# A two-layer graph kernel whose opening runs in another order: aggregation before ranks, row sums beside the first ranks, loads interleaved

## The diff under test

The sync engine's queue issues the first two pieces of x and the first two groups of adj, x0, adj0, x1, adj1; ScalarE issues the rest behind its first mask. GpSimd issues the parameters' loads. TensorE begins with the aggregation of group 0, then totals and row sums of group 0, the same of group 1, and only then ranks of group 0, with the row sums of group 2 between them (`sums`); the aggregation of group 2 is where the loop over groups has it. The matmul that makes `rank_bias` comes after the row sums of group 0. Work on the pieces of x is moved forward on VectorE and ScalarE. A reload of a slot of groups 0 to 2 waits for their row sums, too.

```diff
--- before.py
+++ after.py
@@ -299,23 +299,16 @@
                     sp.dma_start(mask[0:1, n % RING, :, chunks[c]], before[row:row + GROUP, n % RING, :]
                                  ).then_inc(before_in[n % RING], 16)
 
-            def load_parameters():
-                sp.wait_ge(consts, 2)
-                for half in range(2):
-                    rows = halves[half]
-                    sp.dma_start(w1[rows, half, :], w_t[0:F, :]).then_inc(par_in, 16)
-                    sp.dma_start(w2[rows, half, :], w_t[F:2 * F, :]).then_inc(par_in, 16)
-                    sp.dma_start(wn[rows, half, :], weight).then_inc(par_in, 16)
-                    sp.dma_start(bias_col[rows, :], bias.unsqueeze(1)).then_inc(par_in, 16)
-
+            for q in range(2):
+                t0, t1 = pieces[q]
+                sp.dma_start(x_all[:, t0:t1, :], x_t[:, t0:t1, :]).then_inc(x_in[q], 16)
+                sp.dma_start(adj[:, q, :], adj_groups[q]).then_inc(adj_in[q], 16)
             put_before(0)
             put_before(1)
             for n in range(total):
                 s, g = divmod(n, groups)
                 if n + 2 < total:
                     put_before(n + 2)
-                if n == 1:
-                    load_parameters()
 
 
             for q in range(RING):
@@ -396,6 +389,12 @@
             diagonal(merge[:], UNSCALE, 0)
             diagonal(merge[:], UNSCALE / LO_SCALE, -F)
             nc.gpsimd.nop().then_inc(consts, 1)
+            for half in range(2):
+                rows = halves[half]
+                pool.dma_start(w1[rows, half, :], w_t[0:F, :]).then_inc(par_in, 16)
+                pool.dma_start(w2[rows, half, :], w_t[F:2 * F, :]).then_inc(par_in, 16)
+                pool.dma_start(wn[rows, half, :], weight).then_inc(par_in, 16)
+                pool.dma_start(bias_col[rows, :], bias.unsqueeze(1)).then_inc(par_in, 16)
             pool.wait_ge(wmax_part, 1)
             nc.gpsimd.partition_all_reduce(wm[:, 3:4], wm[:, 2:3], P, RMAX).then_inc(wmax_all, 1)
 
@@ -457,16 +456,21 @@
                     pe.wait_ge(neigh_ready, s)
                 for c in range(2):
                     cols = slice(k * STRIP + c * CHUNK, k * STRIP + (c + 1) * CHUNK)
-                    if n < PE_SUMS:
-
-                        ins = nc.tensor.matmul(e1_ps[halves[c], :], ones[:], adj[:, n % SLOTS, cols],
-                                               start=n == 0 and k == 0, stop=True, skip_group_check=True)
-                        if n == PE_SUMS - 1 and k == GROUP - 1 and c == 1:
-                            ins.then_inc(pe_sums_done, 1)
                     ins = nc.tensor.matmul(l0_ps[halves[c], :], h_all[:, place(tau), :], adj[:, n % SLOTS, cols], start=tau == 0,
                                            stop=True, skip_group_check=True)
                 if k == GROUP - 1:
                     ins.then_inc(l0_done, 1)
+
+            def sums(n, k):
+
+                if k == 0:
+                    pe.wait_ge(adj_in[n % SLOTS], 16)
+                for c in range(2):
+                    cols = slice(k * STRIP + c * CHUNK, k * STRIP + (c + 1) * CHUNK)
+                    ins = nc.tensor.matmul(e1_ps[halves[c], :], ones[:], adj[:, n % SLOTS, cols], start=n == 0 and k == 0,
+                                           stop=True, skip_group_check=True)
+                if k == GROUP - 1:
+                    ins.then_inc(pe_sums_done, 1)
 
             def direct(t):
 
@@ -565,25 +569,30 @@
             end_at = {(0, 0): [end_agg], (8, 1): [end_h1t], (8, 3): [end_support], (9, 2): [end_own]}
             early_at = {(12, 1): [end_ht], (13, 1): [end_linear], (15, 2): [end_degree]}
 
-            pe.wait_ge(consts, 1)
             pe.wait_ge(fills, 2)
-            nc.tensor.matmul(e0_ps[:, 0:1], here[:], below[:], start=True, stop=True).then_inc(rank_bias_ps, 1)
-
+            for k in range(GROUP):
+                l0(0, k)
             totals(0)
             for k in range(GROUP):
-                l0(0, k)
+                sums(0, k)
+            pe.wait_ge(consts, 1)
+            nc.tensor.matmul(e0_ps[:, 0:1], here[:], below[:], start=True, stop=True).then_inc(rank_bias_ps, 1)
+            for k in range(GROUP):
+                l0(1, k)
+            totals(1)
+            for k in range(GROUP):
+                sums(1, k)
             for k in range(GROUP):
                 rank(0, k, 0)
                 rank(0, k, 1)
-                l0(1, k)
+                sums(2, k)
                 if k == 1:
-                    totals(1)
+                    totals(2)
             pe.wait_ge(consts, 2)
-            totals(2)
             waiting = []
             for n in range(1, total):
                 s, g = divmod(n, groups)
-                totals_at = 3 if n < PE_SUMS else 2
+                totals_at = 3 if n == 1 else 2
                 for k in range(GROUP):
                     rank(n, k, 0)
                     opens = g == groups - 1 and k == 0
@@ -698,6 +707,8 @@
             def load(n):
 
                 old = n - SLOTS
+                if old < PE_SUMS:
+                    act.wait_ge(pe_sums_done, old + 1)
                 act.wait_ge(zeros_ready, old + 1)
                 act.wait_ge(mask_ready, old + 1)
                 if old >= PE_SUMS:
@@ -784,33 +795,29 @@
             end_at = {(0, 1): [partial_copy], (3, 0): [rank_v_copy], (7, 0): [x1_std], (8, 1): [h1t_copy],
                       (9, 0): [support_hi], (9, 3): [own_copy], (10, 1): [support_lo]}
             early_at = {(12, 3): [ht_copy]}
-            squares_at = {(1, 3): 3, (4, 0): 4}
-            x_std_at = {(3, 0): 3, (5, 0): 4}
-
-            load_x(0)
-            load_x(1)
+            squares_at = {(0, 3): 3, (1, 3): 4}
+            x_std_at = {(1, 1): 3, (2, 1): 4}
+
+            piece_squares(0)
+            piece_std(0)
+            find_zeros(0)
             load_x(2)
-            open_load(0)
+            open_load(2)
             load_x(3)
-            open_load(1)
             load_x(4)
-            open_load(2)
             open_load(3)
-
-            piece_squares(0)
             piece_squares(1)
-            piece_std(0)
             piece_std(1)
-            find_zeros(0)
+            find_zeros(1)
             act.wait_ge(biases_ready, 2)
             fetch_before(0)
+            fetch_before(1)
             piece_squares(2)
-            find_zeros(1)
+            find_zeros(2)
             piece_std(2)
-            find_zeros(2)
             for n in range(total):
                 s, g = divmod(n, groups)
-                fetch_at = (3, 1) if n < PE_SUMS else (2, 1)
+                fetch_at = (3, 1) if n < 2 else (2, 1)
                 if g == groups - 1:
                     neigh_copy(s)
                 if not is_direct(n) and stored_index(n) >= RING:
@@ -831,8 +838,6 @@
                         load(n + SLOTS)
                     if k == 0 and n and not is_direct(n - 1):
                         store(n - 1)
-                    if n == 0 and k == 1:
-                        fetch_before(1)
                     if (k, 1) == fetch_at and n + 2 < total:
                         fetch_before(n + 2)
                     if s == 0 and (n, k) in squares_at:
@@ -840,7 +845,7 @@
                     if s == 0 and (n, k) in x_std_at:
                         piece_std(x_std_at[n, k])
                     if (n, k) == (PE_SUMS, 0):
-                        act.wait_ge(pe_sums_done, 1)
+                        act.wait_ge(pe_sums_done, PE_SUMS)
                         nc.scalar.activation(pe_sums, e1_ps[:], ACT.Copy, scale=1.0 / F).then_inc(pe_sums_ready, 1)
                     if s:
                         for part in end_at.get((g, k), []):
@@ -1108,20 +1113,20 @@
                       9: [residue]}
 
             piece_centre(0)
-            piece_centre(1)
             piece_variance(0)
-            piece_variance(1)
             piece_h(0)
             masks(0)
+            piece_centre(1)
+            piece_variance(1)
+            piece_h(1)
             biases()
-            piece_h(1)
             masks(1)
             piece_centre(2)
             masks(2)
             piece_variance(2)
             piece_h(2)
-            opening = {1: [(piece_centre, 3)], 2: [(piece_variance, 3), (piece_h, 3)], 3: [(piece_centre, 4)],
-                       4: [(piece_variance, 4), (piece_h, 4)]}
+            piece_centre(3)
+            opening = {1: [(piece_variance, 3), (piece_h, 3), (piece_centre, 4)], 2: [(piece_variance, 4), (piece_h, 4)]}
 
             for n in range(1, total):
                 s, g = divmod(n, groups)
```

## What the kernel has to compute

```python
# layer 0
h = relu(layernorm(x))
deg = sum(adj, axis=1, keepdims=True)
x = x + concatenate([h, adj @ h / (deg + 1)], axis=-1) @ W.T
# layer 1
h = relu(layernorm(x))
support = h @ weight
mask = adj != 0
rank = cumsum(mask, axis=1)
k = minimum(rank[:, -1:], 100)
pos = rank - (rank[:, -1:] - k)
w = mask * where(pos > 0, 0.5 ** (k - pos), 0)
x = x + w @ support + bias
```

## Where the time went without the edit

| | |
|---|---|
| median of 3 runs | 1173.1 us (1169.44 to 1176.08) |
| profiled execution, its own time | 1175.99 us |
| its span | 1174.3 us |
| PE busy | 1122.3 us (96%) |
| DVE busy | 984.5 us (84%) |
| ACT busy | 906.0 us (77%) |
| POOL busy | 56.9 us (5%) |
| DMA, mean over the span | 309 GB/s |
| chain that ended last | PE 66%, DVE 18%, ACT 5%, DMA 5%, issue 4% |

### Its profile

The page is one execution under the profiler, slowest core; times in us unless marked ns, Lnnn a source line. Parts: engine busy times, 40 slices in busy tenths (PEclk is TensorE's granted clock), DMA queues, the critical chain, the costliest instruction groups (busy, mean ns, idle before and its releaser), DMA issues.

```text
span 1174.3 us, 18119 instructions
## 1 busy us (share of the span) xinstructions
PE 1122.3 (96%) x7086; PEld 471.5 (40%) x7101; DVE 984.5 (84%) x576; ACT 906.0 (77%) x1154; POOL 56.9 (5%) x76
## 2 busy tenths in 40 slices
PE   4979999999999999999999999999999999999998
PEld 1423343334344434443344344434443444444443
DVE  6399979998998899889878986898679868788876
ACT  2668868887987798879777877797778777797673
POOL 2000000100010001000000000000000000020000
PEclk9989989999999999999999999999999999999999
DMA  8789979998998799879977987697669762878872
GB/s 357 251 274 389 406 286 421 364 394 303 409 361 312 290 410 367 311 294 411 343 267 263 408 311 263 237 400 308 252 226 347 300 223 95 302 264 299 309 257 81
DMA packets 47907, 363.07 MB, mean 309 GB/s; under 512 B 7696, under 2 KB 8720, under 8 KB 31440
## 3 DMA queue, kind: packets, MB, share of 16 engines
q10 hardware_dynamic: 30960, 313.54, 69.7%
q1 hardware_dynamic: 14640, 44.41, 10.7%
q0 software_dynamic: 2224, 3.97, 1.0%
HBM read 315.72 MB, written 45.09 MB: 307 GB/s over the span
## 4 chain that ended last, share of the span: by engine, by line
PE 66%; DVE 18%; ACT 5%; DMA 5%; issue 4%; ACTq 1%; SPq 0%; DVEq 0%
PE l L466 23%; PE rank L444 11%; DVE deg_acc L1001 9%; PE tot L429 7%; DVE mask L987 6%; PE rank L646 5%; PE part L646 5%; PE part L482 4%; PE part L444 3%; DMA codes<-code 2%; ACT w_direct L717 2%; DMA adj<-adj_t 2%; ACT code L722 2%; PE e L503 1%; PE e L528 1%
## 5 line engine op out<-in xcount | busy, mean ns | idle before, releaser
L466 PE MATMUL l<-adj,h_all 128*64 128x512 f32 x2048 | 528.8, 595 | 1.3 <-ACT neigh_t L741 1.3
L1001 DVE TENSOR_TENSOR deg_acc<-deg_acc,adj 128x4096 f32<-128x4096 f32 x117 | 517.0, 4419 | 0.0
L987 DVE TENSOR_SCALAR mask<-adj 128x3072 bf16<-128x3072 f32 x128 | 225.0, 1758 | 113.1 <-PE rank L444 91.0
L717 ACT ACTIVATE w_direct<-rank 128x512 int16<-128x512 f32 x276 | 160.3, 597 | 68.7 <-PE rank L444 64.7
L444 PE MATMUL rank<-mask,here 128*64 128x512 bf16 x944 | 182.5, 386 | 9.6 <-ACT w_direct L717 5.4
L722 ACT ACTIVATE code<-part 128x1024 uint8<-128x1024 f32 x148 | 151.2, 1021 | 42.0 <-PE part L444 40.9
L466 PEld LDWEIGHTS l<-adj,h_all 128*64 128x64 f32 x2048 | 146.5, 138 | 73.4 <-issue 12.9
L695 ACT ACTIVATE mask<-adj 128x1024 bf16<-128x1024 f32 x128 | 134.5, 1051 | 2.7 <-DMA adj<-adj_t 2.7
L722 ACT ACTIVATE code<-rank,rank_bias 128x1024 uint8<-128x1024 f32 (+1 forms) x90 | 93.3, 1038 | 39.6 <-PE rank L444 35.6
L444 PE MATMUL part<-mask,here 128*64 128x512 bf16 x592 | 116.6, 388 | 0.6 <-ACT code L722 0.4
L444 PEld LDWEIGHTS rank<-mask,here 128*64 128x64 bf16 x944 | 53.2, 109 | 159.1 <-ACT code L722 58.4
(11 more groups left out here) (155 smaller groups left out, 869.4 us busy)
## 6 DMA issues: line engine op xcount, KB each, us to landing
adj<-adj_t ACTq DMA_DIRECT2D x128, 2048.0 KB, 9.5
codes<-code ACTq DMA_DIRECT2D x82, 512.0 KB, 11.1
adj<-codes SPq DMA_DIRECT2D x45, 512.0 KB, 4.9
mask<-codes SPq DMA_DIRECT2D x18, 512.0 KB, 5.0
code<-codes SPq DMA_DIRECT2D x10, 512.0 KB, 4.9
deg_acc<-codes SPq DMA_DIRECT2D x9, 512.0 KB, 5.0
mask<-before SPq DMA_DIRECT2D x256, 4.0 KB
adj_v<-rows_t POOLq DMA_DIRECT2D x8, 256.0 KB, 5.8
```

The lines of the kernel that those rows point to most:

```text
L466: ins = nc.tensor.matmul(l0_ps[halves[c], :], h_all[:, place(tau), :], adj[:, n % SLOTS, cols], start=tau == 0, stop=True, skip_group_chec ...
L717: nc.scalar.activation(w_direct[:, k % 2, cols].bitcast(I16), rank_ps[:, cols], ACT.Relu, bias=bias, scale=CODE_UNIT).then_inc(relu_done, 1)
L987: nc.vector.tensor_scalar(mask[:, n % RING, OWN_TILE + 1:, :].rearrange("p k i -> p (k i)"), adj[:, n % SLOTS, (OWN_TILE + 1) * STRIP:], 0 ...
L1001: nc.vector.tensor_tensor(deg_acc[:], deg_acc[:], adj[:, n % SLOTS, :], ALU.add).then_inc(deg_added, 1)
```

## Expected

TensorE, busy for 96% of the span, was taken to bound the kernel. Totals of group 7 starting 16 us earlier, including 5.5 us from the start, less 1.5 us for DMA, made 14.5 us: 1158.5 us, range 1152 to 1169.

## Timing with the edit

The kernel now needs 1.0% less time.

The kernel with the new opening takes 1161.46 us (median of 7 runs, 1159.63 to 1165.28), beside 1175.52 us (1169.44 to 1177.15) for the kernel before in the same comparison. The ratio is 0.9897, with a 95% interval of 0.988 to 0.9914: faster by 0.9 to 1.2%. The span of the profiled execution falls from 1174.3 to 1159.7 us, by 14.6 us.

A forecast was written before the change was run, and what follows sets the result against it.

The forecast's parts named there:

- 32 of the first 81.8 us are idle or slow: TensorE before the totals of group 7: full-speed work is about 49.5 us, the other 32 us idle or slow.
- The start moves from 16.5 to about 11 us: 5.5 us: TensorE's first instruction: starts with group 0's aggregation once its adj lands near 11 us, 5.5 us earlier.
- The totals of group 7 should start near 66 us: TensorE in the first strip: totals of group 7 start near 66 instead of 81.83 us, 16 us earlier.
- The two stalls of ScalarE: Opening, squares and deviation of x's last piece: two stalls of 2 to 3 us replace VectorE's 7.12 us wait.
- I take 1.5 us off for the DMA: First strip: DMA, already full at 406 GB/s after the opening, leaves an earlier stream no slack, costing 1.5 us.
- The strongest way to the other side: First strip: running totals' transfers and code stores queue behind full DMA engines, spending the gain by strip's end; 1172 us.
- The shift should reach the end: After group 7's totals: TensorE is nearly always busy, so the 16 us shift should carry to the kernel's end.
- The sum: Whole kernel: 16 us earlier at group 7's totals, less 1.5 us for the DMA, makes 14.5 us.

## Review

### Why the prediction was right

The prediction added up an earlier start of TensorE (5.5 us) and waits and slow stretches that would go once the last pieces of x were ready earlier, 16 us together up to the totals of group 7, less 1.5 us for full DMA engines behind them. The time was forecast to fall by 14.5 us, to 1158.5 us, within 1152 to 1169. It fell by 14.1 us by the medians, to 1161.5 us (by 12.1 us as the ratio 0.9897 has it). The kernel before was slower in this comparison (1175.5 us) than in the three runs that the forecast started from (1173.1 us), and those 2.4 us are most of the distance between 1158.5 and 1161.5.

**The main cause is the earlier work on the last pieces of x, on VectorE and ScalarE.** With this part alone put into the kernel before, it took 1163.8 us, beside 1174.7: 10.9 us less, ratio 0.9919 (0.9894 to 0.9945). With everything of the change but this part it took 1169.3 us, 5.4 us less than before. With everything but the earlier start of TensorE it took 1164.8 us, no less than with the earlier pieces alone; so the new order of matmuls and loads shows no gain of its own beyond the earlier start. The mechanism is VectorE's order. It waited 7.12 us for a deviation that ScalarE computed late in its own program, and the masks stood behind that wait; TensorE then waited 6.8 us for masks, in gaps of up to 3.13 us. With the work moved forward, VectorE's wait is 0.28 us and TensorE's waits for masks before 84 us are gone.

**"32 of the first 81.8 us are idle or slow."** Right, and the slow part matters. After the first gap of 3.13 us the granted clock showed 0.53 and 0.62 in two steps of 2 us, near the lower of the two levels (1.2 GHz), around the end of the second 0.79, 0.50 and 0.85, and full clock without the gaps. Each cost up to 1.7 us on top of the wait. The Trainium skill, on the page "TensorE: Matmul & The Clock Gate", Part 1, has the array drop to half its clock after idling and come back after sustained work. The trace agrees behind both of these gaps, with 0.50 in the slowest step. It does not show it behind every gap: with the pieces late and the rest of the change in, a wait of 3.13 us left the clock at 1.00. From the totals of group 4 to those of group 8 the pieces' order saved 10.35 us where the waits for masks were 6.8.

**"The start moves from 16.5 to about 11 us: 5.5 us."** The start moved by 6.3 us, to 10.22 us. But it was not worth 6.3 us. With TensorE held back in the changed kernel nearly to the old start (15.5 us) the time was 1164.8 us, 3.3 us above, and the stream of work at the last strip was 3.65 us behind for 5.3 us of start. Beside late pieces the start seems to have been worth more: with everything of the change but the earlier pieces TensorE started 6.1 us earlier than before, and the stream at the last strip was 6.4 us ahead.

**"The totals of group 7 should start near 66 us."** They started at 68.45. The two stalls of ScalarE forecast as 2 to 3 us each were 1.44 us (the squares) and 1.28 us (the deviation), and TensorE lost 2.5 us to them in all. It lost 1.3 us more to the transfers that return the running totals. The stalls were in the sum, at a price on TensorE that the prediction doesn't state; the transfers' 1.3 us were not. Where the other 1.1 us of the difference come from is open.

**"I take 1.5 us off for the DMA."** The mechanism was right and the size too small. With 7.7 MB of the first strip's code stores cut out (a kernel whose result is no longer the reference's) the strip ended 3.8 us earlier beside the early start and 1.0 us earlier beside the late one; the difference, 2.8 us, is what the earlier stream pays for full DMA engines, by one profile of each kernel. The chain of the changed kernel shows the pace of the first strip (start, duration, what):

```profile
57.27 0.59 ACT before L695
...
57.87 0.57 SPq L299
...
58.49 5.85 DMA mask<-before
...
64.38 0.41 PE rank L443 x2
```

ScalarE writes a group's totals, the sync engine sends them back to row 0 of the mask, and 5.85 us later the first rank may start. This wait took TensorE 3.6 us in the first 260 us of the changed kernel, and none where the start was late; there ScalarE waited 3.9 us for its own code stores between 60 and 140 us, against 0.9 us. With the stores cut out the wait for the totals fell to 0.2 us and the time fell from 1161.5 to 1158.4 us; and there the start was worth nearly its full size: held back by 6.3 us, TensorE was 5.9 us behind at the strip's end. So the full DMA engines eat about two fifths of the earlier start by the strip's end (5.3 us put in, 3.1 us left). The Trainium skill, "DMA: Bandwidth & Descriptors", section "Queues, rings and completion order", has each DMA engine take turns between its queues packet by packet. By that alone a 4 KB transfer would not stand behind whole 2 MB loads; this trace has 5.85 us for it, and no run here splits that time up.

**The strongest way to the other side**, in which the returning totals and code stores spend the whole gain by the end of the strip (1172 us), was the right place to look, but it takes 3.6 us of waits and not 14.

**"The shift should reach the end."** It does, and it grew on the way. The stream was 13.4 us ahead at group 7, 12.8 us at the end of strip 0, 14.7 us at the end of strip 1 and 15.2 us from strip 2 to strip 7; the whole span is 14.6 us shorter. The growth at the opening of strip 1 is again one of the clock. Steps of 2 us there, the kernel before and then the changed one, the granted clock again third from the end:

```profile
152.00:154.00 2.00, 2.00 (x16) 2.00 (x15) 0.26 (x1) 0.00 (x0) 0.37 (x1) 0.71 0.92 381
154.00:156.00 2.00, 2.00 (x9) 1.38 (x11) 0.37 (x2) 0.00 (x0) 0.00 (x0) 0.50 0.61 246
156.00:158.00 2.00, 2.00 (x10) 0.70 (x8) 0.20 (x1) 0.27 (x1) 0.00 (x0) 0.50 0.08 33
158.00:160.00 2.00, 2.00 (x9) 0.36 (x5) 2.00 (x2) 1.33 (x2) 0.00 (x0) 0.58 0.00 0
```

```profile
140.00:142.00 2.00, 2.00 (x16) 1.79 (x17) 0.37 (x2) 0.00 (x0) 0.00 (x0) 0.71 0.95 372
142.00:144.00 2.00, 2.00 (x9) 0.47 (x7) 0.00 (x0) 0.00 (x0) 0.00 (x0) 0.50 0.45 181
144.00:146.00 2.00, 2.00 (x14) 0.97 (x11) 1.68 (x2) 1.75 (x3) 0.00 (x0) 0.93 0.08 33
```

Both kernels pass a stretch at half the clock, about 7 us long in the kernel before and about 3.5 in the changed one; between the totals of the first and the third group of strip 1 the shift grows from 12.8 to 14.4 us. With only the order of the loads put back to what it was, the long stretch was there again. By the rows the clock's shortfall is 3.4 us before and 1.7 us after, which is the size of the growth. What decides the length of the stretch was not tried, and the rows are from one execution of each kernel; these 1.6 us of the result were not forecast, and it is luck that they fell on this side.

**The sum** came out close because two errors cancel. Up to group 7 the forecast had 16 us, 5.5 for the start and so 10.5 for the pieces; measured were 13.4 us, with the pieces at 9.3 us when moved alone and 7.9 us beside the early start. From group 7 to the last strip it had a loss of 1.5 us, and measured was a gain of 1.8 us: 0.6 us lost up to group 13, where the DMA's waits are in part made up for by the slow clock that the kernel before has after 81.8 us and the changed one has not, then 1.9 us won in strip 1 and 0.5 us in strip 2.

### What to carry to other kernels

When two engines prepare data for a third, look for the one long wait of a helper that sits in front of urgent work in its own program: moving the partner's steps forward changed three tables of positions here and was worth 10.9 of 1174.7 us. Price a gap of some 3 us on TensorE as the gap and up to 1.7 us for a slow clock behind it. And an earlier start is worth its full size only if the DMA engines have room in the stretch that follows; where they moved some 400 GB/s, here, about three fifths of it were left at the end of the first strip.

### What the runs showed of the hardware

- A wait of TensorE of 3.1 us was followed by two steps of 2 us at 0.53 and 0.62 of the clock, while waits of 1.76 and 0.73 us in the changed kernel left the clock at 1.00. The length of the wait alone does not decide it: with the pieces late, a wait of 3.13 us left the clock at 1.00 and one of 2.22 us was followed by a step at 0.50.
- TensorE also fell to half its clock at the opening of strip 1, in steps in which it is modelled as busy for the full 2 us (152 to 160 us in the kernel before). The last gap before it, of 1.27 us, ends at 145.69 us, some 7 us earlier; the reason is open.
- In the changed kernel a 4 KB transfer took 5.85 to 7.07 us after its issue on the chain that ended last, while 2 MB loads ran beside it; cutting the DMA share between 20 and 140 us from 0.96 to 0.88 took TensorE's waits for these transfers from 3.6 to 0.2 us.
